# Moving the quantizer of every fourth chunk to VectorE, and bounding one gap's filler, in an eight-core attention kernel

## The edit

In chunks 3 and 7 the quantizer instruction is a `tensor_scalar` on VectorE, put at the head of the background list of VectorE work, and what follows it is queued 2200 ns earlier in the program's time model. The filler that one gap may take in chunk 7 is at most 600 ns, and what is left is divided by all the chunk's gaps and no longer by eight fewer. A filler that is opened while another is half done takes the other bank.

```diff
         def open_bank(fl):
-            n = min((0, 1), key=lambda k: bank_time[k])
+            held = st["open"][1] if st["open"] is not None else None
+            n = min((k for k in (0, 1) if k != held),
+                    key=lambda k: bank_time[k])
...
+            if state["g"] % 4 == 3:
+                bg.insert(0, (1000.0, lambda: quant_v(n)))
+                return
             wait("s", tok_sm[n])
...
             tok_q16[n] = bump("s")
+            quantized(n, 2200.0)
+
+        def quant_v(n):
+            if n:
+                wait("v", tok_qt8[n - 1])
+
+            def f(eng):
+                eng.drain()
+                eng.tensor_scalar(
+                    Q16[:, :], zt(n), sm(n, 13, 14), sm(n, 14, 15), ALU.mult,
+                    ALU.add).then_inc(sem["v"], 1)
+            emit("v", f)
+            tok_q16[n] = bump("v")
+            quantized(n, 0.0)
+
+        def quantized(n, ns):
             def integers():
...
-            later(2200.0, lambda: bg.insert(0, (400.0, integers)))
+            later(ns, lambda: bg.insert(0, (400.0, integers)))
...
-            later(2500.0, queue_resid)
+            later(ns + 300.0, queue_resid)
...
-            gaps = [2 * len(pairs[g]) - (8 if g == NCH - 1 else 0)]
+            gaps = [2 * len(pairs[g])]

             def gap():
-                fill(left() / max(1, gaps[0]))
+                ns = left() / max(1, gaps[0])
+                if g == NCH - 1:
+                    ns = min(ns, 600.0)
+                fill(ns)
                 gaps[0] -= 1
```

## The computation

```python
# per sequence: x (2048, 1024) f32, 16 heads of 64
scores = einsum(Q, K) / sqrt(64)              # causal
attn = softmax(where(causal, scores, -1e9))
x = layernorm(x + (attn @ V) @ WO.T)

# feed-forward with quantized activations
x_norm = x * rsqrt(mean(x * x, axis=-1) + 1e-6)
scale = 127.0 / clip(max(abs(x_norm), axis=-1), 1e-5, None)
x_q = clip(round(x_norm * scale), -128, 127) / scale
y = layernorm(x + (x_q @ (w_int8 * weight_scale).T + bias))
```

## Baseline

| what | value |
|---|---|
| time, median of 3 runs | 991.94 us (988.67 to 992.06) |
| the profiled execution's own time | 989.07 us |
| its span on the slowest core, core 0 | 987.4 us (all cores 982.3 to 987.4) |
| TensorE (PE) busy | 926.2 us, 94% |
| ScalarE (ACT) busy | 684.5 us, 69% |
| VectorE (DVE) busy | 528.6 us, 54% |
| GpSimd (POOL) busy | 224.0 us, 23% |
| quantizer, L867 on ScalarE | 32 instructions, 39.7 us |
| exponentials, L572 on ScalarE | 576 instructions, 586.8 us |

### Its profile

The page is one execution under the profiler, slowest core; times in us unless marked ns, Lnnn a source line. Parts: engine busy times, 40 slices in busy tenths (PEclk is TensorE's granted clock), DMA queues, the critical chain, the costliest instruction groups (busy, mean ns, idle before and its releaser), DMA issues.

```text
span 987.4 us, 23423 instructions; the slowest of 8 cores (982.3 to 987.4 us)
## 1 busy us (share of the span) xinstructions
PE 926.2 (94%) x8713; PEld 422.0 (43%) x8713; DVE 528.6 (54%) x1283; ACT 684.5 (69%) x710; POOL 224.0 (23%) x295
## 2 busy tenths in 40 slices
PE   2999999999999999999999999999999999999985
PEld 0444444444444433333444444444444444445542
DVE  0111188537874256543148738852787427776744
ACT  0136666777777799899744566777777779899840
POOL 5014322221212111212122322222212112121200
PEclk9999999999999999999999999999999999998988
DMA  9999542510143042311242341242423201133111
GB/s 117 144 169 204 73 64 35 147 56 18 43 94 97 10 57 46 84 54 40 48 68 42 90 125 34 60 112 54 66 50 86 92 15 18 31 105 106 39 60 33
DMA packets 99694, 71.25 MB, mean 72 GB/s; under 512 B 70656, under 2 KB 89088, under 8 KB 99584
## 3 DMA queue, kind: packets, MB, share of 16 engines
q1 hardware_dynamic: 78768, 50.88, 21.3%
q0 software_dynamic: 20816, 18.88, 14.6%
HBM read 55.05 MB, written 16.78 MB: 73 GB/s over the span
## 4 chain that ended last, share of the span: by engine, by line
PE 78%; DMA 6%; ACT 5%; DVE 5%; issue 3%; POOL 2%; DVEq 1%; SPq 0%; POOLq 0%; ACTq 0%
PE ps L326 47%; PE ps L659 16%; PE ps L543 15%; DMA WV<-wvt 4%; ACT PT L572 4%; DMA QT<-QB 1%; DVE OS L706 1%; DVEq L790 1%; DVE SM L791 1%; POOL PT L588 0%; DVE SM L797 0%; DVE Z L773 0%; DVE SM L702 0%; ACT Q L867 0%; POOL WK L150 0%
## 5 line engine op out<-in xcount | busy, mean ns | idle before, releaser
L572 ACT ACTIVATE PT<-ps,SM 128x1024 bf16<-128x1024 f32 (+2 forms) x576 | 586.8, 1065 | 159.4 <-PE ps L543 156.7
L588 POOL TENSOR_TENSOR PT<-PT,MASK 128x256 bf16<-128x256 bf16 (+1 forms) x192 | 159.4, 838 | 506.8 <-ACT PT L572 506.7
L659 PE MATMUL ps<-VX,PT 128*128 128x65 bf16 x4352 | 235.5, 195 | 12.1 <-DVE OS L706 9.3
L659 PEld LDWEIGHTS ps<-VX,PT 128*128 128x128 bf16 x4352 | 179.5, 98 | 155.7 <-issue 113.9
L543 PE MATMUL ps<-QO,KT 64*128 64x512 bf16 (+2 forms) x1744 | 193.2, 304 | 12.5 <-ACT PT L572 10.9
L326 PE MATMUL ps<-XT,WK 128*128 128x512 bf16 x512 | 128.8, 382 | 18.0 <-DMA XT<-xt 18.0
L326 PE MATMUL ps<-W,QT 128*128 128x512 bf16 x512 | 137.7, 387 | 5.8 <-DMA QT<-QB 5.5
L326 PE MATMUL ps<-WO,QO 128*128 128x512 bf16 x512 | 134.5, 378 | 3.4 <-issue 1.6
L543 PEld LDWEIGHTS ps<-QO,KT 64*128 64x128 bf16 x1744 | 59.2, 95 | 183.7 <-issue 178.1
L326 PE MATMUL ps<-XT,WQ 128*128 128x512 bf16 x512 | 129.3, 380 | 0.4 <-DMA WQ<-wqt 0.4
L326 PE MATMUL ps<-WV,XT 128*128 128x512 bf16 x512 | 126.0, 378 | 1.6 <-DMA WV<-wvt 1.6
(11 more groups left out here) (56 smaller groups left out, 569.9 us busy)
## 6 DMA issues: line engine op xcount, KB each, us to landing
Z<-x SPq DMA_DIRECT2D x32, 512.0 KB, 4.6
y<-Z SPq DMA_DIRECT2D x31, 512.0 KB, 2.7
XT<-xt POOLq DMA_DIRECT2D x7, 1024.0 KB, 12.0
WK<-wkt POOLq DMA_DIRECT2D x4, 512.0 KB, 22.6
WQ<-wqt POOLq DMA_DIRECT2D x4, 512.0 KB, 25.6
WV<-wvt POOLq DMA_DIRECT2D x2, 1024.0 KB, 42.7
WO<-wot POOLq DMA_DIRECT2D x1, 2048.0 KB, 71.4
W<-w8t POOLq DMA_DIRECT2D x1, 2048.0 KB, 85.4
```

The source lines that it names most:

```text
L572: emit("s", lambda eng: eng.activation(dst, src, AF.Exp, bias=EB, scale=0.125).then_inc(sem["s"], 1))
L588: emit("g", lambda eng: eng.tensor_tensor(blk, blk, msk, ALU.mult).then_inc(sem["m"], 1))
L659: last = eng.matmul(ps[:, o_at + s_ * o_head + q * 65: o_at + s_ * o_head + q * 65 + 65], PT[:, pt0 + s_ * 512 + c0: pt0 + s_ * 512 + c0 + ...
```

## A guess before measuring

TensorE's own idle time, about 7 us over a chunk, was taken to bound the gain from the quantizer's move; 2 + 1.5 + 3 = 6.5 us off 991.94 gave about 985.5, predicted as 986 us, range 979 to 993.

## Timing with the edit

The kernel now needs 0.67% less time.

| | before | after |
|---|---|---|
| time, median | 991.94 us | 983.06 us |
| ratio of times, with 95% interval | | 0.9933 (0.992 to 0.9946) |
| span of the profiled execution, by core | 982.3 to 987.4 us | 975.5 to 980.4 us |
| exponentials, ScalarE busy in them | 586.8 us | 588.6 us |
| ScalarE busy | 684.5 us | 676.2 us |

What follows compares the result with a forecast made beforehand.

Steps and rivals of the forecast that it cites:

- 2 us for chunk 3: Chunk 3: four quantizer tiles move, ScalarE loses 5.0 us and VectorE gains 3.2; 2 us of gain counted.
- 1.5 us for chunk 7: Chunk 7: about seven quantizer tiles move, ScalarE loses 8.7 us; 1.5 us of gain counted, as VectorE is fuller there.
- 3 us for the filler bound: End of chunk 7: spreading tile 30's ffn block removes at most the wait and the dummies, 4.9 us; 3 us counted.
- the one named first: Chunks 3 and 7: exponentials pace the units, and work between two on ScalarE delays scores of the next unit but one.
- its own 1.26 us in 20: Chunk 3: TensorE's idle time, 1.26 us in 20, about 7 us over a chunk, bounds the gain; ScalarE causes only part.
- the wait for the transpose: End of chunk 7: TensorE waits 1.60 us for the transpose before tile 30's ffn matmuls; counted within the 4.9 us at most.
- late pieces push the last tile: End of chunk 7: filler pieces that are late push the last tile, so 3 us counted of at most 4.9 us.
- The way to a slower kernel: VectorE, in order: 11 passes at 0.8 us delay normalising a head's output, cost 8.8 us, about 997 us; slower: 0.11.

## Looking back

### Why the prediction was right, and where its sum was not

**The total.** Forecast was a gain of 6.5 us and a time of 986 us; measured were 6.6 us by the ratio and 983.06 us. That the sum came out so near is luck. Its terms were 2 us for chunk 3 and 1.5 us for chunk 7, both for the quantizer, and 3 us for the filler bound; the quantizer's move alone gave 8.4 us (0.9915 of 989.67, the median of before in that session) where 3.5 were counted, and the bound on top of it gave nothing where 3 were. The main cause of the outcome is the one named first: the quantizer's time on ScalarE in the two chunks where exponentials pace TensorE. With the quantizer moved to VectorE and the filler left as it was, the kernel took 981.32 us, 0.9915 of before; with the whole change, but an activation of 1.06 us put on ScalarE for each quantizer taken off it, it took 988.79 us, 0.999 of before. The accounts below go by stage: chunk 3 and chunk 7 are each counted from their first exponential to the next chunk's first, or to the last exponential of all, the tail is what follows it, and the times are means of the eight cores of one profiled execution.

**ScalarE paces chunk 3: right, and the term a little small.** The quantizer leaves ScalarE 5.0 us of chunk 3, and 2 us of gain were counted. The chunk became 2.9 us shorter (139.0 to 136.1), so 58% of the freed time came through; on cores without half clock in the chunk it was 2.7 us (138.8 to 136.1), 53%. Of the 4.2 us given back to ScalarE by the added activations, 1.6 us or 38% came through. The forecast held TensorE's idle time, put at about 7 us a chunk, for the bound of the gain; by its own 1.26 us in 20 a chunk of 139 us has 8.8. The wait rows alone would have undersold the gain. TensorE's idle time put down to exponentials in chunk 3 was, by the waits of a core of each:

```profile
PE ps L543 <- ACT PT L572: 3.0, 7, 0.5
```

```profile
PE ps L545 <- ACT PT L574: 1.5, 5, 0.5
```

The first is core 0 before, the second core 5 after (us in total, times, longest). Half of the gain is in this difference; the rest was never idle time in the record, since busy matmul time there contains waits shorter than the modelled ends resolve, or "issue". This last point is a reading of the rows, and no run isolates it.

**Chunk 7: the term of 1.5 us was much too small.** With the quantizer moved alone, chunk 7 and the tail took 177.3 us against 183.8, 6.5 us less. Three things are in it. Up to the third exponential from the end, chunk 7 ran 2.7 us ahead of before (139.8 against 142.5 us from its first exponential, on core 0 of the one and core 1 of the other). Core 1 before stood at half clock for 3.4 us of that, which by the estimate below is about 1 us, so some 1.8 us are left for the exponentials that no longer stand behind a quantizer. Then tile 30's ffn block, which on that core before waited 1.3 us for the transpose of the quantized tile, waited for nothing: the exponentials there start 3.9 us apart and not 5.3. That is 4.1 us together; the wait for the transpose was given by the forecast to the filler bound, though a faster quantizer chain removes it too. The remaining 2.4 us, by subtraction, go with the clock: before, the mean core spent 10.2 us of chunk 7 at half clock, with the quantizer moved alone 0.4 us.

**What the clock adds.** The forecast had no term for it. Before, chunk 7 took 149.8 us on a core with 3.4 us at half clock and 153.6 us on the one with 17.1 us, 0.28 us for each such microsecond; carried on to none, that gives 148.8 us, an estimate. A core without half clock in chunk 7 took 145.8 us with the quantizer moved alone, 145.7 with the filler bounded alone, 143.2 with both, and 147.0 with both and the added activations. So of the 7.2 us by which the mean core's chunk 7 became shorter, about 5.6 are the work itself and about 1.6 the clock. With the tails of the least disturbed cores (30.6 us before, 30.5 with the move alone, 33.4 with both) and 2.7 us for chunk 3, the clock left out, the move alone gives about 5.8 us and the whole change about 5.5.

**The filler bound: 3 us were added for it, and it added nothing.** By itself it is real: with the quantizer left on ScalarE and only the filler of the last chunk bounded, the kernel took 984.13 us, 0.9946 of before. But put on top of the move, it went from 981.32 to 983.06 us; the two intervals, 0.9915 (0.990 to 0.993) and 0.9933 (0.992 to 0.9946), overlap, so a loss of the whole kernel is not shown, but no gain is left either. This is the step of the prediction that failed: the 3 us were added to the quantizer's terms as if the two were independent, with too small a price for what the bound does to the tail. The stages show it. In chunk 7 itself, by the cores without half clock and the estimate above, the two nearly add up: 3.0 us for the move alone, 3.1 for the bound alone, 5.6 for both. It is the tail that takes the bound's gain back: 1.1 us with the bound alone (31.7 against 30.6 on the shortest cores), 2.8 with both. With both, chunk 7 is 1.5 us shorter than with the move alone (144.5 against 146.0), and the tail 3.3 us longer (34.7 against 31.4); on the shortest cores 2.4 shorter and 2.9 longer. The forecast had said in passing that late pieces push the last tile, and allowed 1.9 us of 4.9 for it; in fact the whole block of 16 matmuls was late. On the least disturbed cores it put 5.3 us between the last exponential and tile 31's wo matmuls, where there were 3.7. These are core 1 before and core 5 after, block (`W,QT`), exponentials and wo matmuls (`WO,QO`):

```profile
945.56 3.61 PE L326 MATMUL ps<-W,QT 128*128 128x512 bf16 x16 [1.30 <-DMA QT<-QB]
...
949.61 2.12 ACT L572 ACTIVATE PT<-ps,SM 128x1024 bf16<-128x1024 f32 x2 [4.17 <-PE ps L543]
...
955.41 3.61 PE L326 MATMUL ps<-WO,QO 128*128 128x512 bf16 x16 [0.54 <-DMA QO<-OS]
```

```profile
931.47 10.59 ACT L574 ACTIVATE PT<-ps,SM 128x1024 bf16<-128x1024 f32 x10 [0.43 <-PE ps L545]
...
943.53 3.62 PE L328 MATMUL ps<-W,QT 128*128 128x512 bf16 x16
...
947.33 3.61 PE L328 MATMUL ps<-WO,QO 128*128 128x512 bf16 x16 [0.18 <-issue]
...
950.18 0.69 DVE L968 BATCH_NORM_STATS2 SM<-Z 128x6 f32<-128x512 f32 x1
...
956.99 0.16 DVE L827 TENSOR_TENSOR SM<-SM 128x1 f32<-128x1 f32 x1
```

The forecast had read this end from core 0 before, where the block took 5.30 us and ScalarE idled 6.22 us, 3.4 us of it at half clock; core 1, at full clock there, shows 3.61 and 4.17 us, so there was less to gain than its rows said. Behind the block, VectorE has tile 30's layer norm (L968) to do among tile 31's statistics, and from the start of the wo matmuls to the last of tile 31's row statistics (L825 before, L827 after) it takes 9.7 us where it took 8.3, both before the change and with the move alone. The 1.6 and 1.4 us make up the 2.9. With the bound alone, the same matmuls were spread between the units before the last exponential, and the tail of the least disturbed core was 31.7 us.

That the tail would be short again with tile 30's block put behind tile 31's wo matmuls is what this reading says, but no run shows it, and none shows the quantizer's move in one of the two chunks only.

**The way to a slower kernel did not come.** It was that eleven passes of 0.8 us on VectorE, in order with the normalising of each head's output, would all be exposed and cost 8.8 us. The passes took 0.81 us, but TensorE's waits for that normalising, over the whole span, rose only from 9.3 to 11.1 us on the profiled cores.

**A small loss not foreseen.** Chunks 4 to 6 take 0.7 us longer after (322.6 against 321.8), and as much with the move alone. With the bound alone it is 0.2 us, although that kernel differs from before only in chunk 7, so 0.2 us is what two executions can differ by, and about 0.5 us remain. They lie in chunks 5 and 6 (102.1 to 102.4 us and 123.1 to 123.3). TensorE's work stands there in the same order as before, and the cause stays open.

### What to carry to other kernels

Where two engines are both over 90% busy, time taken off one of them counts only in part. Here 53 to 58% of what left ScalarE came off chunk 3, and where 4.2 and 7.4 us were put back, chunk 3 grew by 38% and chunk 7 by about half of them. Two remedies at the same place can't simply be added: here they nearly added up in the chunk they were made for, but together they moved a block of work behind it, to where the end of the kernel hangs on it. Measure each alone, and both. Split the span at events that every variant has, such as the first exponential of a chunk, before explaining a total: a gain of 7.2 us and a loss of 2.7 us were hidden in this one. And compare cores without half clock beside the means, for a change in the order of the work changes that too.

### What the runs showed of the hardware

TensorE's granted clock falls to half in the middle of dense work. On core 0 before, windows around one such stretch, and the same stretch with the quantizer moved alone:

```profile
890.00:906.60 16.60, 15.35 (x241) 8.06 (x237) 12.65 (x37) 15.10 (x16) 3.48 (x6) 1.00 0.44 133
906.60:913.40 6.80, 6.53 (x85) 4.58 (x86) 3.89 (x17) 6.44 (x7) 0.74 (x2) 0.50 0.32 52
913.40:940.70 27.30, 24.77 (x382) 13.49 (x380) 20.62 (x56) 23.62 (x23) 6.14 (x9) 1.00 0.14 37
```

```profile
890.00:906.60 16.60, 15.47 (x256) 8.71 (x257) 12.79 (x37) 15.11 (x15) 3.33 (x5) 1.00 0.46 136
906.60:913.40 6.80, 5.60 (x94) 3.37 (x93) 5.56 (x21) 5.55 (x6) 1.74 (x2) 1.00 0.25 48
```

TensorE had been 92% busy (15.35 of 16.60 us) at 2.4 GHz when the clock went to 1.2 GHz for 6.8 us, and it came back while TensorE was 96% busy. In chunk 7 the mean core stood at half clock for 10.2 us before, 3.2 after, and not at all with the bound alone. What goes with it in time depends on the work under it: before, chunk 7 took 149.8 us on a core with 3.4 us of half clock and 153.6 us on the one with 17.1 us; in the tail, the core that stood at half clock only in the last 5.0 us of its span took 30.6 us, and the seven that stood there for another 3.4 us some 10 us earlier took 32.0 to 32.4. The ffn block of 16 matmuls took 5.30 us on core 0 before, 3.4 us of them at half clock, and 3.61 us on core 1 at full clock. Why these stretches are more frequent in one order of the work than in another stays open: they follow the variants here, but no run set them by themselves.

The quantizer on ScalarE took 1240 ns. The Trainium skill, in "ScalarE: Activation LUTs", section "What ACT_TABLE_LOAD costs", gives 280 ns and 0.833 ns an element for an activation with a pointer as bias, and 93 ns for each further pointer; for 1024 elements with both bias and scale from pointers that would be an estimate of 1226 ns, and the trace agrees within 14 ns.
